# The last expert stage: rows split into 16-bit halves before the scatter, and tiles loaded by a transposing DMA

## The chip, the cores and the metric

The kernel runs on one core of a Trainium2 chip. The metric is the time of one execution on the device in microseconds (us). The kernel before takes 2514.39 us, the median of 3 runs (2511.84 to 2517.56).

PE is TensorE, DVE VectorE, ACT ScalarE, POOL GpSimd, SP SyncE (here it only issues DMAs). PEld is PE's weight load, which overlaps its products.

## The reference, cut to what matters

A decoder of two layers on 32 sequences of 128 rows of 128 numbers. The change touches only the last step of the second layer, a mixture of 64 experts, each with 128 hidden units, of which every row takes 4:

```python
xf = x.reshape(-1, d)                       # 4096 rows of 128, normalised
sel = jax.nn.sigmoid(xf @ expert_sel.T)     # 64 scores a row
sel_val, sel_idx = jax.lax.top_k(sel, 4)
gates = gates.at[jnp.arange(N)[:, None], sel_idx].set(sel_val)
h = jnp.einsum('nd,kde->nke', xf, keys)
scores = jax.nn.relu(h) * gates[:, :, None]
out = jnp.einsum('nke,kev->nv', scores, values)   # added to x
```

The kernel does not compute all 64 experts for each row. It copies each row to the 4 experts that it chose, and works only on those copies.

## The kernel before, in words

The last stage is `layer1_experts` (line 1804), written engine by engine: each engine has its own program, and semaphores tie them. It works in two halves of 16 sequences. The order of one half:

1. **Routing.** DVE normalises the rows (`centre`, L1973, into `xn`), PE multiplies them with the selection weights, ACT takes the sigmoid (L2176), DVE finds the four best (`choose`) and numbers the copies so that those of one expert stand next to each other in slots, filled up to tiles of 128 slots (`addresses`, L2021 to 2042). `slot` is the number of a copy's slot; `address` is the same number with its bits permuted, so that slot p of tile j of a group of four tiles is row 4p+j of the group. That order lets one partition's four rows lie side by side in DRAM.
2. **Scatter.** POOL writes each row four times into the DRAM buffer `slots_in`, with an indirect DMA for each sequence and choice: 64 for a half, of 128 rows of 512 bytes (L1940).
3. **Product loop.** A half has 128 tiles of 128 slots, in 32 groups of four, in 8 turns of four groups. For each group, SP loads 256 KB into `xg` (`load`, L1907). PE turns the four tiles (`turn_tiles`, L2281, into PSUM `turned`). ACT rounds the turned rows to 16 bits (`x_high`, L2188, into `xh`), DVE subtracts to get the rest (`x_low`, L2107, into `xl`). PE multiplies with the expert's first weights in three 16-bit products a tile (`up`, L2290: high with high, low with high, high with low), 12 in a group. ACT and DVE take the rectified result apart in the same way (`h_high` L2193, `h_low` L2113), and PE multiplies with the second weights (`down`, L2300, 12 products). DVE copies out the even groups (L2120), ACT the odd ones (L2199), and ACT's queue writes them to the DRAM buffer `slots_out` (L2203). Before each `up`, PE's own program loads the four experts' numbers from a table into its registers (`experts_of`, L2305), since they address the weights.
4. **Gather and combine.** POOL gathers four result rows for each row (L1950), 16 indirect DMAs for four sequences, 128 in all; DVE multiplies them with the gates and adds them to `xres` (`combine`, L2128); SP writes the output. The first half's gathers run beside the second half's product loop, and DVE does three of the eight `combine`s at the ends of that loop's turns. The second half's 64 gathers come after everything. DVE also computes the gates, three operations at the end of each turn (L2091 to 2098).

What sets the order in the loop: PE's program is `up(r)`, then `turn_tiles(r+2)` if that is in the turn, then `down(r-1)`; after the fourth group it turns the next turn's first two groups and ends with `down(3)`. So two groups are always turned ahead. ACT and DVE follow the same scheme (`flow_turn`, L1872: second, first, third), and the last turn of a half is written out without the work for the next. `up(r)` waits for `xl` of its group and for the `hl` of the group two before, whose PSUM bank it takes. `down(r-1)` waits for its `hl`. SP loads group r when PE has turned group r-4. A half's first load waits until all of its scatters have landed.

POOL scatters both halves in one go, so the second half's rows are written while the first half's loop runs. The weights are loaded and taken apart before the loop (`high`, `low`), which PE waits for as a whole.

## Time and profile before

| | |
|---|---|
| median of 3 runs | 2514.39 us |
| the profiled execution | 2516.77 us |
| its span on the core | 2515.0 us |
| last expert stage in it | 2075 us to the end |
| product loop of the first half | 2200.36 to about 2303 us |
| product loop of the second half | 2304.63 to about 2419 us |
| granted clock of TensorE, mean | 0.812 |

All positions in the trace are us from the span's start. A busy share of an engine is an average over stages that have different limits, so the whole-kernel shares (PE 77%, DVE 68%, ACT 58%, POOL 23%) say little about this stage: the rows further down are taken from it alone. A granted clock of 0.5 is TensorE's lower level (1.2 GHz), 1.0 the higher one (2.4 GHz). "Idle before" is what an engine waited before an instruction; the name behind the arrow is what the trace holds for the releaser, and "issue" is idle time for which it shows no releaser.

### The profile page before, as it was taken

To read this page: it belongs to the slowest core of one execution; us is meant where nothing else is said; L and a number is where in the kernel's file an instruction comes from. 1 tells how busy PE (TensorE), PEld (TensorE's weight loads), DVE (VectorE), ACT (ScalarE), POOL (GpSimd) and SP (SyncE) were. 2 spreads that over 40 slices of the span, in tenths; PEclk is the share of its full clock that TensorE was granted. 3 is DMA by queue.
4 is the path that set the end of the run, shared out by engine and by line. 5 is a ranking of instruction groups with operands and counts; after the bars stand their busy time and mean duration, and the time that the engine had idled before them with its cause. 6 is when DMAs were issued, how large, how long until landed. Compare 5 with 4: busy or idle time off the path is not lost. (4 is left out here: it accounts for less than half of the span.)

```text
span 2515.0 us, 52834 instructions
## 1 busy us (share of the span) xinstructions
PE 1938.6 (77%) x16854; PEld 1511.6 (60%) x16855; DVE 1721.3 (68%) x5990; ACT 1448.7 (58%) x3664; POOL 578.1 (23%) x670
## 2 busy tenths in 40 slices
PE   4889898669999959999999947777777665088730
PEld 3666666647667748888888835555554444066620
DVE  1777776437677746666666649999999977466652
ACT  1888888139889935555555526667666651244310
POOL 1000000110100001111111112222222224773646
PEclk8999999559999979999999965656566655599875
DMA  4000000610000000000000000000000001565532
GB/s 95 6 7 5 5 6 2 248 46 10 17 12 10 2 25 1 1 0 0 0 0 0 0 12 6 4 5 4 5 4 5 2 1 44 183 210 185 183 113 56
DMA packets 92364, 95.57 MB, mean 38 GB/s; under 512 B 24338, under 2 KB 68546, under 8 KB 90178
## 3 DMA queue, kind: packets, MB, share of 16 engines
q1 hardware_dynamic: 74818, 60.31, 7.9%
q0 software_dynamic: 8192, 16.79, 2.2%
q10 hardware_dynamic: 9216, 16.78, 1.8%
q8 instruction: 67, 1.10, 0.2%
q14 instruction: 71, 0.58, 0.1%
HBM read 49.79 MB, written 44.06 MB: 37 GB/s over the span
## 5 line engine op out<-in xcount | busy, mean ns | idle before, releaser
L970 DVE TENSOR_TENSOR f_hidden_low<-f_hidden,f_hidden_high 128x512 f16<-128x512 f32 x256 | 185.7, 731 | 107.2 <-ACT f_hidden_high L1087 106.6
L1317 ACT ACTIVATE s_ex<-s_bank,s_nmx 128x128 f32<-128x128 f32 x512 | 146.4, 369 | 159.9 <-DVE s_nmx L1272 159.9
L1543 POOL TENSOR_TENSOR c_sc<-c_over,c_ex 128x512 f32<-128x512 bf16 x128 | 148.6, 1161 | 378.6 <-DVE c_over L1621 291.5
L1682 ACT ACTIVATE c_ex<-c_sc,c_nmx 128x128 f32<-128x128 f32 x512 | 163.5, 391 | 64.2 <-POOL c_sc L1543 53.4
L1083 ACT ACTIVATE f_hidden<-f_up,f_b 128x512 f32<-128x512 f32 x256 | 174.9, 683 | 22.0 <-PE f_up L1040 21.8
L1211 POOL TENSOR_TENSOR s_rstd<-s_mom,s_neghalf 128x1 f32<-128x1 f32 x128 | 70.3, 549 | 491.0 <-DVE s_mom L179 491.0
L511 ACT ACTIVATE eh<-eh,nmx 128x128 f32<-128x128 f32 x512 | 163.9, 397 | 24.8 <-DVE nmx L438 24.8
L1052 PE MATMUL f_down<-f_w_high,f_hidden_high 128*128 128x128 f16 x1024 | 175.1, 219 | 1.2 <-DVE f_hidden_low L970 1.2
L1052 PE MATMUL f_down<-f_w_low,f_hidden_high 128*128 128x128 f16 x1024 | 175.0, 219 | 0.0
L1052 PE MATMUL f_down<-f_w_high,f_hidden_low 128*128 128x128 f16 x1024 | 174.9, 219 | 0.0
L1087 ACT CAST f_hidden_high<-f_hidden 128x512 f16<-128x512 f32 x256 | 158.2, 618 | 8.1
L1769 PE MATMUL c_bank<-c_ident,c_sc 128*128 128x128 f32 x512 | 124.1, 389 | 40.7 <-POOL c_sc L1543 40.0
L1375 PE MATMUL s_bank<-s_kt,s_qt 64*128 64x128 f32 x1024 | 149.7, 287 | 0.0
L1950 POOL DMA_INDIRECT e_yg<-slots_out,e_address x128 | 123.6, 965 | 106.2 <-DMA slots_out<-e_yo 54.6
L1375 PEld LDWEIGHTS s_bank<-s_kt,s_qt 64*128 64x128 f32 x1024 | 125.0, 189 | 34.0 <-issue 34.0
L1940 POOL DMA_INDIRECT slots_in<-e_xn,e_address x128 | 127.6, 997 | 53.0 <-issue 38.7
L1606 DVE MATCH_REPLACE8 c_rest<-c_top,c_sc 128x128 f32<-128x128 f32 x512 | 135.0, 273 | 0.0
L1398 PE MATMUL s_bank<-s_va,s_pt 128*128 128x65 f32 x1024 | 128.2, 274 | 0.3 <-ACT s_pt L1323 0.3
L1398 PEld LDWEIGHTS s_bank<-s_va,s_pt 128*128 128x128 f32 x1024 | 123.5, 193 | 4.4 <-ACT s_pt L1323 0.6
L1769 PEld LDWEIGHTS c_bank<-c_ident,c_sc 128*128 128x128 f32 x512 | 86.7, 201 | 65.6 <-issue 64.8
L1597 DVE MAX8 c_top<-c_sc 128x8 f32<-128x128 f32 x512 | 111.0, 278 | 14.8 <-ACT c_sc L1675 13.2
L1323 ACT COPY s_pt<-s_bank 128x512 f32<-128x512 f32 x128 | 76.2, 596 | 74.4 <-PE s_bank L1387 74.4
(377 smaller groups left out, 5657.6 us busy)
## 6 DMA issues: line engine op xcount, KB each, us to landing
slots_in<-r_zeros SPq DMA_DIRECT2D x16, 1024.0 KB
e_xg<-slots_in SPq DMA_DIRECT2D x64, 256.0 KB, 3.1
slots_out<-e_yo ACTq DMA_DIRECT2D x64, 256.0 KB
f_w<-in_L_ffn_W SPq DMA_DIRECT2D x16, 256.0 KB, 3.0
e_staged<-in_L_ffn_keys SPq DMA_DIRECT2D x16, 256.0 KB, 3.6
e_staged<-in_L_ffn_values SPq DMA_DIRECT2D x16, 256.0 KB, 3.7
xres<-in_x SPq DMA_DIRECT2D x4, 512.0 KB, 6.1
cx<-in_ctx SPq DMA_DIRECT2D x32, 64.0 KB, 1.8
```

The costliest lines, as they stand in the source:

```text
L511: m = act.activation(eh[:, s, h * P:(h + 1) * P], eh[:, s, h * P:(h + 1) * P], ACT.Exp, bias=nmx[:, s, h:h + 1])
L970: eng.tensor_tensor(hidden_parts[1][:, n % RING, c, :], hidden[:, n % RING, c, :], hidden_parts[0][:, n % RING, c, :], ALU.subtract).then_ ...
L1052: m = pe.matmul(down[n % DOWN][:, k * P:(k + 1) * P], hidden_parts[x][:, n % RING, c, k * P:(k + 1) * P], w2_parts[w][:, n // GROUPS, c * ...
L1083: act.activation(hidden[:, n % RING, c, :], up[j % UP][:, :], func, bias=b1[:, s, c:c + 1] if b1_dram is not None else 0.0).then_inc(hidde ...
L1087: act.copy(hidden_parts[0][:, n % RING, c, :], hidden[:, n % RING, c, :]).then_inc(hidden_high, 1)
L1317: m = act.activation(ex[:, s, h * P:(h + 1) * P], bank[s][g % 2][:, h % HG * P:(h % HG + 1) * P], ACT.Exp, bias=nmx[:, s, h:h + 1])
L1375: m = pe.matmul(out[:, j * P:(j + 1) * P], qt[r, s, HG * (g % 2) + j, :], kt[r, s, :], start=False, stop=True, skip_group_check=True, tile ...
L1398: m = pe.matmul(bank[s][g % 2][:, j * (D + 1):(j + 1) * (D + 1)], pt[:, s, h * P:(h + 1) * P], va[:, s, :], start=True, stop=True)
L1543: pool.tensor_tensor(sc[:, s, g * 512:(g + 1) * 512].rearrange("p (h k) -> p h k", h=HG), over[:, s, :, :], ex[:, s, :].rearrange("p (h k) ...
L1606: m = dve.match_replace(rest[:, s, h % HG, :], top[:, s, h, :], sc[:, s, h * P:(h + 1) * P], -3.0e38)
L1682: m = act.activation(ex[:, s, h % HG * P:(h % HG + 1) * P], sc[:, s, h * P:(h + 1) * P], ACT.Exp, bias=nmx[:, s, h:h + 1])
L1769: m = pe.transpose(bank[s][g % 2][:, j * P:(j + 1) * P], sc[:, s, h * P:(h + 1) * P], ident[:, :])
```

## The change: what it does, and the diff

**Before the scatter.** A new buffer `halves` holds each normalised row as 128 16-bit high parts and 128 16-bit low parts, 512 bytes as before. ACT casts the high parts, eight sequences (1024 columns) at a time, four casts in all, between the copies of the turned rows and the sigmoid. The low parts are subtracted by POOL for the first half (two operations, after its four powers) and by DVE for the second (two operations, after `centre(3)` and ahead of `choose(2)`).

**Scatter.** POOL scatters `halves` rather than `xn`, to `slot` rather than `address`: slot p of tile j is now row 128j+p of its group, plain order. It waits for `slot` (a new semaphore, two small steps earlier in `addresses`) and for the low parts. `address` is still used for the results.

**Loop.** SP loads a group by one transposing DMA of 512 rows by 256 16-bit columns, straight into `xt2`: 128 partitions, high and low, 512 slots. `turn_tiles`, `x_high`, `x_low` and their buffers and semaphores are gone. `up` reads `xt2`. SP loads group r when `up` of group r-4 is done, since `up` is now the last reader. The loops run all eight turns, with no last turn written out (DVE's second half, with the `combine`s, is still written out).

The core of the diff:

```diff
+            for b in range(HBANKS):                     # POOL, after power(b)
+                part = slice(b * SB, (b + 1) * SB)
+                pool.wait_ge(rows_high, b + 1)
+                pool.tensor_tensor(halves[:, part, 1, :], xn[:, part, :], halves[:, part, 0, :],
+                                   ALU.subtract).then_inc(rows_low[0], 1)
             for b in range(BANKS):
-                pool.wait_ge(address_ready, b + 1)
+                pool.wait_ge(slot_ready, b + 1)
+                pool.wait_ge(rows_low[b // HBANKS], b % HBANKS + 1)
...
-                        pool.indirect_dma_start(xs, bass.IndirectOffsetOnAxis(ap=address[:, q, k:k + 1], axis=0),
-                                                xn[:, q, :], None).then_inc(scattered[b // HBANKS], 16)
+                        pool.indirect_dma_start(xs, bass.IndirectOffsetOnAxis(ap=slot[:, q, k:k + 1], axis=0),
+                                                halves[:, q, :, :].rearrange("p n d -> p (n d)"), None
+                                                ).then_inc(scattered[b // HBANKS], 16)
...
             def load(i, r):
-                sp.wait_ge(rows_ps, i * RING + (r + 1))
-                sp.dma_start(xg[:, r, :, :], rows_of(xs, i, r)).then_inc(rows_in[r], 16)
+                sp.wait_ge(up_ps, i * RING + (r + 1))
+                sp.dma_start_transpose(xt2[:, r, :, :], xs[bass.ds((i * RING + r) * (TG * P), TG * P), :]
+                                       ).then_inc(rows_in[r], 16)
...
+            for b in range(HBANKS, BANKS):              # DVE, between centre(3) and choose(2)
+                part = slice(b * SB, (b + 1) * SB)
+                dve.wait_ge(rows_high, b + 1)
+                dve.tensor_tensor(halves[:, part, 1, :], xn[:, part, :], halves[:, part, 0, :], ALU.subtract
+                                  ).then_inc(rows_low[1], 1)
...
                     turned_rows(2 * b + 1)
+                    act.copy(halves[:, b * SB:(b + 1) * SB, 0, :], xn[:, b * SB:(b + 1) * SB, :]).then_inc(rows_high, 1)
...
-            def turn_tiles(i, r):
-                pe.wait_ge(rows_in[r], i * 16 + 16)
-                pe.wait_ge(xl_ready, i * RING + (r + 1))
-                for j in range(TG):
-                    m = pe.transpose(turned[r % 2][:, j * P:(j + 1) * P], xg[:, r, j, :], ident[:, :])
-                m.then_inc(rows_ps, 1)
             def up(i, r, e):
-                pe.wait_ge(xl_ready, i * RING + (r + 1 + 2))
+                pe.wait_ge(rows_in[r], i * 16 + 16)
                 pe.wait_ge(hl_ready, i * RING + (r + 1))
                 for j in range(TG):
                     cols = slice(j * P, (j + 1) * P)
-                    for n, (w, x) in enumerate(((0, xh), (0, xl), (1, xh))):
-                        m = pe.matmul(bank[2 + r % 2][:, cols], weight(e[j], w), x[:, r % XR, cols],
+                    for n, (w, x) in enumerate(((0, 0), (0, 1), (1, 0))):
+                        m = pe.matmul(bank[2 + r % 2][:, cols], weight(e[j], w), xt2[:, r, x, cols],
                                       start=n == 0, stop=n == 2)
```

How PE's program stands in the loop, from the end of `up(0)` to the start of `up(1)`. First before (`e1_bank0` is the PSUM buffer `turned`, `e1_whose` the table of experts' numbers):

```order
L2290 MATMUL e1_bank2<-e1_xh,e1_wts 128x128
L2281 MATMUL e1_bank0<-e1_ident,e1_xg 128x128 [waits a0_xt_ps_0,a0_xn_0]
L2281 MATMUL e1_bank0<-e1_ident,e1_xg 128x128 x3
L2305 TENSOR_LOAD e1_whose
L2290 ISA [waits a0_xt_ps_3,a0_xt_ps_0]
L2290 MATMUL e1_bank3<-e1_xh,e1_wts 128x128
```

And now, the same place:

```order
L2271 MATMUL e1_bank2<-e1_xt2,e1_wts 128x128
L2286 ISA
L2286 TENSOR_LOAD e1_whose
L2267 REGISTER_ALU [waits a0_xn_3]
L2271 ISA [waits a0_xt_0]
L2271 MATMUL e1_bank3<-e1_xt2,e1_wts 128x128 x2
```

The four transposes are gone; the load of the experts' numbers now follows `up(0)` at once.

DVE's program in the second half, one turn. First before (`e1_xl` is `x_low`, `e1_hl` is `h_low`, `e1_yo` the result, `e1_same` and `e1_gate` the gates):

```order
L2113 SCALAR_TENSOR_TENSOR e1_hl<-e1_bank2,e1_hh 128x512 [waits a0_xt_0,a0_xt_ps_2]
L2107 TENSOR_TENSOR e1_xl<-e1_bank0,e1_xh 128x512 [waits a0_xt_ps_1,a0_xn_3]
L2113 SCALAR_TENSOR_TENSOR e1_hl<-e1_bank3,e1_hh 128x512 [waits a0_xt_0,a0_xt_ps_2]
L2107 TENSOR_TENSOR e1_xl<-e1_bank1,e1_xh 128x512 [waits a0_xt_ps_1,a0_xn_3]
L2120 COPY e1_yo<-e1_bank4 128x512 [waits a0_xt_3,a0_xt_0]
L2113 SCALAR_TENSOR_TENSOR e1_hl<-e1_bank2,e1_hh 128x512 [waits a0_xt_0,a0_xt_ps_2]
L2113 SCALAR_TENSOR_TENSOR e1_hl<-e1_bank3,e1_hh 128x512 [waits a0_xt_0,a0_xt_ps_2]
L2120 COPY e1_yo<-e1_bank4 128x512 [waits a0_v_ps_1,a0_xt_0]
L2107 TENSOR_TENSOR e1_xl<-e1_bank0,e1_xh 128x512 [waits a0_xt_ps_1,a0_xn_3]
L2107 TENSOR_TENSOR e1_xl<-e1_bank1,e1_xh 128x512 [waits a0_xt_ps_1,a0_xn_3]
L2091 TENSOR_TENSOR e1_same<-e1_place,e1_kept 128x512 [waits a0_var_3]
```

And now:

```order
L2113 SCALAR_TENSOR_TENSOR e1_hl<-e1_bank2,e1_hh 128x512 [waits a0_xt_1,a0_xt_ps_3]
L2113 SCALAR_TENSOR_TENSOR e1_hl<-e1_bank3,e1_hh 128x512 [waits a0_xt_1,a0_xt_ps_3]
L2120 COPY e1_yo<-e1_bank4 128x512 [waits a0_v_ps_0,a0_xt_1]
L2113 SCALAR_TENSOR_TENSOR e1_hl<-e1_bank2,e1_hh 128x512 [waits a0_xt_1,a0_xt_ps_3]
L2113 SCALAR_TENSOR_TENSOR e1_hl<-e1_bank3,e1_hh 128x512 [waits a0_xt_1,a0_xt_ps_3]
L2120 COPY e1_yo<-e1_bank4 128x512 [waits a0_v_ps_2,a0_xt_1]
L2098 TENSOR_TENSOR e1_same<-e1_place,e1_kept 128x512 [waits a0_rstd_0]
```

Four of DVE's operations a turn are gone; the rest keep their order.

## Rows read from the trace of the kernel before

**Rows 1.** four stretches of the last stage, busy us (and instructions) of each engine

```profile
core 0: us, PE busy (x) PEld busy (x) DVE busy (x) ACT busy (x) POOL busy (x), PEclk, DMA share, GB/s
...
2109.00:2197.00 88.00, 17.01 (x71) 12.80 (x71) 45.69 (x159) 22.89 (x38) 67.88 (x67) 0.50 0.43 136
2197.00:2304.00 107.00, 87.71 (x904) 70.46 (x904) 67.43 (x105) 46.73 (x82) 59.58 (x62) 0.94 0.59 201
2304.00:2420.00 116.00, 88.11 (x888) 71.70 (x888) 79.82 (x152) 44.72 (x79) 62.41 (x64) 0.88 0.57 177
2420.00:2515.00 95.00, 0.00 (x0) 0.00 (x0) 23.17 (x81) 0.00 (x0) 61.16 (x64) 0.51 0.24 64
```

**Rows 2.** the chain of waits where the product loop starts: start us, us, what

```profile
2192.56 2.22 DMA slots_in<-e_xn,e_address
...
2194.79 2.67 DMA e_xg<-slots_in
...
2200.36 1.46 PE e_bank L2290 x12
```

**Rows 3.** timeline of PE, one turn: start us, us, instruction, idle before it

```profile
2277.55 0.23 PE L2290 MATMUL e_bank<-e_xh,e_wts 128*128 128x128 f16 x1 [0.71 <-DVE e_xl L2107]
...
2280.09 0.23 PE L2290 MATMUL e_bank<-e_xh,e_wts 128*128 128x128 f16 x1 [0.77 <-issue]
...
2281.09 0.63 PE L2281 MATMUL e_bank<-e_ident,e_xg 128*128 128x128 f32 x4
...
2283.01 0.23 PE L2290 MATMUL e_bank<-e_xh,e_wts 128*128 128x128 f16 x1 [0.53 <-DVE e_hl L2113]
...
2285.83 0.23 PE L2290 MATMUL e_bank<-e_xh,e_wts 128*128 128x128 f16 x1 [0.53 <-DVE e_hl L2113]
...
2288.04 1.09 PE L2281 MATMUL e_bank<-e_ident,e_xg 128*128 128x128 f32 x8
...
2290.34 0.23 PE L2290 MATMUL e_bank<-e_xh,e_wts 128*128 128x128 f16 x1 [0.54 <-DVE e_xl L2107]
```

**Rows 4.** timeline of PE, start of the second half and its last turn's wait

```profile
2304.63 0.23 PE L2290 MATMUL e_bank<-e_xh,e_wts 128*128 128x128 f16 x1 [1.81 <-DVE e_xl L2107]
...
2411.10 0.41 PE L2300 MATMUL e_bank<-e_wts,e_hh 128*128 x2 [4.24 <-DVE e_hl L2113]
```

**Rows 5.** timeline of ACT and DVE behind an up product; DVE's combine

```profile
2271.17 0.60 ACT L2193 ACTIVATE e_hh<-e_bank 128x512 f16<-128x512 f32 x1 [1.86 <-PE e_bank L2290]
...
2271.80 0.69 DVE L2113 SCALAR_TENSOR_TENSOR e_hl<-e_bank,e_hh 128x512 f16<-128x512 f32 x1 [1.00 <-ACT e_hh L2193]
...
2280.00 0.68 DVE L2113 SCALAR_TENSOR_TENSOR e_hl<-e_bank,e_hh 128x512 f16<-128x512 f32 x1
...
2345.51 4.67 DVE L2128 SCALAR_TENSOR_TENSOR xres<-e_yg,e_gate,xres 128x128 f32<-128x128 f32 x16
```

**Rows 6.** timeline from routing to the first row scatters

```profile
2096.83 0.60 ACT L2176 ACTIVATE e_sel<-e_bank 128x512 f32<-128x512 f32 x1 [2.91 <-PE e_bank L2227]
...
2107.57 0.18 DVE L2030 TENSOR_SCALAR e_slot<-e_kept 128x32 int32<-128x32 f32 x1
...
2108.40 0.19 DVE L2040 TENSOR_TENSOR e_address<-e_slot_hi,e_slot_tile 128x32 int32<-128x32 int32 x1
...
2108.90 1.22 POOL L1940 DMA_INDIRECT slots_in<-e_xn,e_address  x1 [14.33 <-DVE e_address L2040]
...
2110.42 0.96 POOL L1940 DMA_INDIRECT slots_in<-e_xn,e_address  x1 [0.30 <-issue]
```

**Rows 7.** SP's DMA queue in the product loop, 2197 to 2420: packets, MB, share

```profile
q1 hardware_dynamic: 10657, 17.29, 25.3%
```

**Rows 8.** DMA while the bias table loads, 28.3 to 33.4 us, 256-byte pieces

```profile
q1 hardware_dynamic: 4128, 1.05, 115.4%
```

**Rows 9.** DMA while rearranged weights load, 10.6 to 15.4 us, 32-byte pieces

```profile
q1 hardware_dynamic: 4203, 0.18, 52.1%
```

**Rows 10.** GpSimd's groups by shape: a subtraction into 16 bits

```profile
L1011 POOL TENSOR_TENSOR f_w_low<-f_w,f_w_high 128x512 f16<-128x512 f32 x8 | 11.9, 1490 | 0.0
```

More of the change, by code:

```diff
@@ L1870, in rows_of, with flow_turn, flow @@
             return dram[bass.ds((i * RING + r) * (TG * P), TG * P), :].rearrange("(p j) d -> p j d", j=TG)
[L1872 removed]
+        def flow_turn(i, hidden, result):
             for r in range(RING):
[L1874 to L1876 removed]
+                hidden(i, r)
                 if r:
[L1878 to L1890 removed]
+                    result(i, r - 1)
+            result(i, RING - 1)
+        def flow(eng, h, hidden, result):
+            with eng.Fori(h * TURNS, (h + 1) * TURNS) as i:
+                flow_turn(i, hidden, result)
         @block.sync
@@ L2307, in experts_of, with turn @@
                     max_val=(E - 1) * 4 * P, skip_runtime_bounds_check_because="the table holds min(expert, 63)")[1]
-            def turn(i, last):
+            def turn(i):
                 e = {}
@@ L2325, in _ @@
                 pe.wait_ge(whose_ready, h + 1)
-                turn_tiles(h * TURNS, 0)
-                turn_tiles(h * TURNS, 1)
-                with pe.Fori(0, TURNS - 1) as i:
-                    turn(i + h * TURNS, False)
-                turn((h + 1) * TURNS - 1, True)
+                with pe.Fori(h * TURNS, (h + 1) * TURNS) as i:
+                    turn(i)
 def decoder(nc, a, scratch, out):
```

73 lines of the change are left out of this document (18 added, 55 removed).

## The prediction, as it stood before the run

> **What bounds the kernel now.** I read the stretches of the last stage first, since the whole-kernel shares mix stages. The stage has four parts in a row [rows 1]. From 2109 to 2197 POOL scatters (68 of 88 us busy) and the rest waits for it. From 2197 to 2304 and from 2304 to 2420 the product loops run, PE busy 88 of 107 and 88 of 116 us, no other engine above 80. From 2420 POOL gathers, 64 DMAs, PE idle. A scatter takes 0.96 us and 0.30 to the next [rows 6], so 64 of them some 81 us; the change leaves their number and bytes as they are, and likewise the gathers. What can move is the start of the first loop, the time of the two loops, and whether something new waits.
>
> Second, the chain of waits at the loop's start [rows 2]: the last scatter lands 2.22 us after 2192.56, the first load takes 2.67 us to 2197.46, and the first `up` starts at 2200.36. So 2.90 us go into transposing, rounding and subtracting before the first product.
>
> Third, PE's timeline of a turn [rows 3], from `up(0)` at 2277.55 to the next at 2290.34: 12.79 us. The four steps from `up` to `up` are 2.54, 2.92, 2.82 and 4.51 us. Each `up` has an idle of 0.53 to 0.77 ahead of it. The trace names DVE for most, but it had long been done: the `hl` that `up(2)` at 2283.01 waits for is that of group 0, done at 2280.68 [rows 5]. What stands there in PE's program is the load of the experts' numbers. So the loop is bound by PE and its own instruction stream, not by DVE (67 of 107 us busy).
>
> **What the transposes cost.** Their busy time is 4 + 4 + 8 a turn, 0.63 + 0.63 + 1.09 = 2.35 us. But that is not what goes. The step from `up(1)` to `up(2)` holds four transposes, `down(0)` and the numbers' load and takes 2.92; the step from `up(2)` to `up(3)` holds the same without transposes and takes 2.82 [rows 3]. So there four transposes cost 0.10 us: the products behind them come faster, as PE's program has run ahead. Step by step:
> - `up(0)` to `up(1)`, 2.54 now. `up` takes about 1.14, then the load of the numbers with its gap of 0.53: 1.7. Saves 0.84.
> - `up(1)` to `up(2)`: from 2.92 to 2.82. Saves 0.10.
> - `up(2)` to `up(3)`: the same, 2.82.
> - `up(3)` to the next `up(0)`, 4.51 now, with eight transposes between `down(2)` and `down(3)`. They cover a wait: `hl` is ready 0.60 + 0.69 us and hops, about 1.35 us, after its `up` ends [rows 5], at +1.5 for PE, while `down(2)` is done after 1.10. New: `up` 1.11, wait until +1.5, `down(3)` 1.10, gap 0.54: 4.25. Saves 0.26.
>
> Sum 1.20 a turn, so about 11.6 us instead of 12.8. Seven turns from 2200.36 to 2290.34 took 12.85 each, and from 2290.34 to the second half's first `up` at 2304.63 it is 14.3, with an idle of 1.81 for a new start [rows 3, 4]. That start vanishes, as loads of the second half need no turning.
>
> **The sum.**
> 1. Start. `slot` is ready 0.83 us before `address` (2107.57 against 2108.40) [rows 6], so the scatters start and end 0.83 earlier. The first load takes the 2.67 of now or somewhat more; I take 3.2 (below). The 2.90 behind it shrink to a hop of 0.25. Gain 0.83 - 0.55 + 2.65 = 2.9.
> 2. First half: 104.3 us from first `up` to first `up` becomes 8 x 11.65 = 93.2. Gain 11.1.
> 3. Second half: eight turns less 1.2, but the last had no transposes for a next turn: 8.6. Three turns carry a `combine` of 4.67 us on DVE [rows 5], for which PE waits (4.24 in the last) [rows 4]. DVE now has four operations of 0.68 less in a turn, and I give 0.5 for each of the three waits: 1.5. Gain 10.1.
> 4. Gathers: 64 as before, from wherever the loop ends. 0.
>
> Total 24.1. Against the profiled execution, 2516.77 (span 2515.0), that is 2492.7; that execution lies 2.4 above the median 2514.39, so in terms of the median 2490.3. I predict 2491.
>
> **What is added and why I put it at nothing.** ACT's casts, 1024 columns each, twice the 0.60 of 512 [rows 5], 1.2 us. They stand ahead of a sigmoid before which ACT was idle 2.91 [rows 6]. POOL's two subtractions: 1.49 for 512 columns [rows 10], so 3.0 each, 6 us, and POOL was idle 14.33 us before its first scatter [rows 6]. Were POOL later than `slot`, each us would go on the path. DVE's two, 1.4 us each, with waits for ACT's casts delay the second half's routing by some 4 us; queued behind them are `choose`, `regions` and the weights' low parts, needed only when the loop starts some 80 us later, and the second half's addresses, which POOL reaches after 64 scatters.
>
> The second half's scatters end at about 2192.3 + 64 x 1.26 = 2273, land 2.2 later, and with 3.2 for a load the second loop could start at 2279. The first loop now ends at 2197.4 + 93.2 = 2290.6. So 11 us are left before the scatters bind.
>
> **The transposing load, the unknown.** No row shows one. From below it is as quick as the plain load: SP's queue took 25.3% of 223 us for 17.29 MB [rows 7], 0.86 us for 256 KB. From above, if it moved 32-byte pieces (16 slots of a partition): 4203 packets took 52.1% of 4.8 us [rows 9], 0.6 ns each over all engines, so 8192 pieces 4.9 us. The nearest row is the bias table in 256-byte pieces, which is how a row's high and low half lie in DRAM: 115.4% of 5.1 us for 1.05 MB [rows 8], 1.47 us for 256 KB. I take that, 0.6 above the plain one, hence 2.67 + 0.55 for the first load. A load may be as old as three groups, 8.7 us, when its product starts, since SP issues it after `up` of the group four before. In a group of 2.91 us the engines then do 1.47 for the load, some 0.7 for the results and 0.4 for POOL's DMAs, 88%: tight, but under.
>
> The Trainium skill (DMA: Bandwidth & Descriptors, Latency and other measured facts) gives the transposing DMA an effective 261 GB/s with a non-contiguous middle dimension; an estimate from that page is 1.0 us a load, and the sum would stay.
>
> **The rivals.**
> - *A, the loads become the bound; slower.* Place: SP's queue in both loops. Above 2.91 - 0.7 - 0.4 = 1.8 us of the engines' time a load, the group takes as long as its DMAs. At 4.9 a group takes 6.0, a turn 24, and the kernel 16 x 11.2 = 179 us more, less the 5 at start and boundary: 2689. At 2.4 it takes 3.5, a turn 14, and the kernel is 19 slower less the same 5, 2529. For it: nothing in this trace transposes on its way, and DMA engines are already 0.59 busy [rows 1]. Against: 256-byte pieces ran at 1.47. Chance 15%. The Trainium skill (VectorE: DVE Perf Modes, The three transpose paths) gives 1309 ns for one 128 by 128 block by this path; were the eight blocks of a load done one behind the other at that price, an estimate by that page is 10.5 us a load and far above 2689.
> - *B, the loop doesn't get quicker.* PE's instruction stream sets every step, transposes cost 0.10 throughout as between `up(1)` and `up(2)`, and the new wait for `hl` eats that. Then the start (2.9) and the boundary (1.8) are left: 2510. For it: the 2.92 against 2.82. Against: ahead of `up(1)` the gap is the largest, 0.77, behind transposes with nothing to hide them. 13%.
> - *C, the transposes cost their whole busy time.* 2.35 a turn, 10.4; the first loop would end at 2281, just where the second's rows have landed. Gain 2.9 + 21.0 + 16.5 + 1.5 = 42: 2472. For it: PE is the busiest engine. Against: the same pair of steps. 10%.
> - *D, the clock.* PE gets less work, and a granted clock of 0.94 and 0.88 [rows 1] might fall in the loop; at the lower level PE's first `up` took 1.46 [rows 2] where it takes about 1.14 later. Eight such steps a turn cost up to 2.5 us and eat the gain twice; on half of the turns they leave only start and boundary, about 2510, on all of them 2530. 5%.
>
> **How the numbers follow.** The forecast has 57%, A 15, B 13, C 10, D 5. The forecast's own range, with 0.5 to 1.9 us a turn, is 2478 to 2504. For 8 in 10 I add B and C and the near part of A: 2469 to 2522. About 0.2%, 5 us, is what a measurement of this kernel can tell from no change. Faster: forecast, C and most of B, 78%. Same: the rest of B and D, 7%. Slower: A, 15%.
>
> **What would show it.** Right: the first `up` at about 2197.4; `up` to `up` of 1.7, 2.8, 2.8, 4.25; no idle of 1.8 between the halves; SP's queue at some 1.5 us a load; PE's waits with no DMA among the releasers. Wrong: PE waiting for `xt2` from the transposing DMA (A); steps of 2.4 and 4.5 without transposes (B); the second loop's start waiting for scatters (C); a granted clock near 0.5 within the loops (D). It would also be wrong if the scatters took longer than 1.26 us with 16-bit elements, which would go on the path 64 times.

## The result, and the profile after

| | before | after |
|---|---|---|
| median of 20 runs each | 2515.97 us | 2504.12 us |
| the profiled execution (span) | 2516.77 (2515.0) | 2502.61 (2500.8) |
| last stage begins (SP issues `number`'s load) to first `up` | 124.01 | 124.77 |
| first `up` to the end of the last `down` | 218.77 | 206.35 |
| from there to the end of the span | 95.87 | 96.11 |
| the whole last stage | 438.65 | 427.23 |

The ratio of the times is 0.9958, 95% interval 0.994 to 0.9976: faster, by 10.6 us where 24.1 were forecast. The sign held, and 2504 lies in the wide range of 2469 to 2522 and at the upper end of the forecast's own, 2478 to 2504; the size is less than half of what was forecast.

One thing about method first. The last stage begins at 2066 to 2091 us of the span in the kernels run here, although the code ahead of it is the same. The median of one run per kernel therefore says little. All comparisons below are taken from SP's issue of the load of `number`, the first work of the last stage (the expectations call it "the experts' numbers are sent"), which is 2076.35 before and 2073.57 after. Seen like that the change gains 438.65 - 427.23 = 11.4 us.

The stretches of the stage after, as in [rows 1]:

```profile
core 0: us, PE busy (x) PEld busy (x) DVE busy (x) ACT busy (x) POOL busy (x), PEclk, DMA share, GB/s
...
2109.00:2197.00 88.00, 15.50 (x70) 11.36 (x70) 46.60 (x155) 24.78 (x40) 67.90 (x67) 0.52 0.43 136
2197.00:2304.00 107.00, 82.59 (x817) 64.14 (x817) 49.65 (x75) 29.77 (x51) 62.30 (x64) 0.85 0.78 208
2304.00:2410.00 106.00, 74.29 (x720) 57.48 (x719) 62.65 (x131) 27.19 (x46) 60.21 (x64) 0.79 0.75 191
```

In the loops ACT and DVE are relieved (in the first stretch 46.7 to 29.8 us, 67.4 to 49.7), the DMA engines are busier (0.59 to 0.78), and PE is still the busiest, with three tenths of the time idle in the second half. The granted clock fell, from 0.94 and 0.88 to 0.85 and 0.79. The chain of waits at the loop's start, to be put beside [rows 2]:

```profile
2191.83 2.22 DMA slots_in<-e_halves,e_slot
2194.06 4.07 DMA e_xt<-slots_in
2198.34 1.46 PE e_bank L2271 x12
```

The 2.90 us between load and first product are down to 0.21, but the load takes 4.07 instead of 2.67. Part of that 1.40 may lie in the issue. SP's program for four loads in a row, first after, then before:

```profile
2194.06 5.36 SPq L1900 DMA_TRANSPOSE e_xt<-slots_in  x4
```

```profile
2194.79 1.79 SPq L1907 DMA_DIRECT2D e_xg<-slots_in  x4
```

That is 1.34 us for one transposing load and 0.45 for a plain one. PE's idle times in one turn, to be put beside [rows 3]; the instruction is the first of its group, L2271 an `up`, L2281 a `down`:

```profile
2235.97 1.28 PE L2271 MATMUL e_bank<-e_xt,e_wts 128*128 128x128 f16 x12 [0.98 <-issue]
2237.83 1.46 PE L2271 MATMUL e_bank<-e_xt,e_wts 128*128 128x128 f16 x12 [0.59 <-issue]
2240.67 1.09 PE L2271 MATMUL e_bank<-e_xt,e_wts 128*128 128x128 f16 x12 [0.22 <-issue]
2243.47 1.11 PE L2271 MATMUL e_bank<-e_xt,e_wts 128*128 128x128 f16 x12 [0.44 <-issue]
2246.16 0.35 PE L2281 MATMUL e_bank<-e_wts,e_hh 128*128 x2 [0.31 <-DVE e_hl L2113]
2248.41 0.78 PE L2271 MATMUL e_bank<-e_xt,e_wts 128*128 128x128 f16 x8 [1.07 <-issue]
```

The steps are 1.86, 2.84, 2.80 and 4.94 us, a turn 12.44. The gap ahead of a turn's `up(0)` is about 1.0 in the whole loop; before it was 0.71 and 0.54 in [rows 3] and 0.7 to 0.9 in most turns. None of the gaps names a DMA. Between the halves nothing happens any more:

```profile
2295.86 0.35 PE L2281 MATMUL e_bank<-e_wts,e_hh 128*128 x2 [0.31 <-DVE e_hl L2113]
2297.96 1.28 PE L2271 MATMUL e_bank<-e_xt,e_wts 128*128 128x128 f16 x11 [0.91 <-issue]
2341.20 0.41 PE L2281 MATMUL e_bank<-e_wts,e_hh 128*128 x2 [2.51 <-DVE e_hl L2113]
...
2368.73 0.41 PE L2281 MATMUL e_bank<-e_wts,e_hh 128*128 x2 [2.50 <-DVE e_hl L2113]
```

2297.96 is the second half's first `up`; the 1.81 of [rows 4] is a usual gap now. The three waits behind a `combine` are 2.51, 2.50 and 2.11 us; before they were 2.77, 4.00 and 4.24, of which [rows 4] has the last.

### The profile page after: what moved, and what is told of

Its sections match the earlier page's. It is cut to its first block and busy times, and to the rows that moved or that the text cites. A ratio compares the mean times of both kernels' runs of the same rounds, so it can differ in the third digit from the quotient of the medians.

```text
span 2500.8 us, 51968 instructions
## 1 busy us (share of the span) xinstructions
PE 1910.3 (76%) x16598; PEld 1484.1 (59%) x16599; DVE 1686.5 (67%) x5928; ACT 1418.0 (57%) x3604; POOL 584.9 (23%) x672
## 3 DMA queue, kind: packets, MB, share of 16 engines
q8 instruction: 64, 1.05, 0.2%
HBM read 33.01 MB, written 44.06 MB: 31 GB/s over the span
## 5 line engine op out<-in xcount | busy, mean ns | idle before, releaser
L2271 PE MATMUL e_bank<-e_xt,e_wts 128*128 128x128 f16 x768 | 79.6, 260 | 92.6 <-DMA e_xt<-slots_in 58.2
L1940 POOL DMA_INDIRECT slots_in<-e_halves,e_slot x128 | 129.7, 1014 | 49.2 <-issue 38.7
L2271 PEld LDWEIGHTS e_bank<-e_xt,e_wts 128*128 x768 | 62.0, 112 | 110.7 <-issue 105.2
```

The costliest lines, as they stand in the source:

```text
L1940: pool.indirect_dma_start(xs, bass.IndirectOffsetOnAxis(ap=slot[:, q, k:k + 1], axis=0), halves[:, q, :, :].rearrange("p n d -> p (n d)"), ...
L2271: m = pe.matmul(bank[2 + r % 2][:, cols], weight(e[j], w), xt2[:, r, x, cols], start=n == 0, stop=n == 2)
```

## The experiments

Two measures serve for all of them: the **stage**, first `up` product to last `down` product, and the two **halves**, from ACT's first ReLU of `hh` to its 33rd and from there to the 64th (in the trace of the kernel before 104.05 and 110.37 us, after 99.54 and 102.59). Six kernels whose loop is that of the kernel after, or turned out to run like it (the kernel after itself, and the runs below with plain loads, with dummy transposes, with POOL's subtractions left out or held back, and with the old places), had stages of 205.4 to 206.9 us, first halves of 98.8 to 99.5 and second halves of 102.2 to 103.3: differences of 1 us say nothing. Most runs below are one execution each, and so is the one trace of the kernel before.

### Is it the loads? (no)

`dma_start_transpose` replaced by a plain load of the same bytes; the operands are then in another layout than the products need, so the results are not the reference's.

```diff
-    sp.dma_start_transpose(xt2[:, r, :, :], xs[...])
+    sp.dma_start(xt2[:, r, :, :], xs[...].rearrange("(p j) d -> p (j d)", j=TG)...)
```

> The changed kernel, but each group's 256 KB are loaded by a plain DMA into the same buffer and not transposed, so the products work on rows in the wrong layout. Theory P (a turn's 12.4 us are PE's own instruction stream: number loads, register steps, the branch): the turns stay at 12.3 to 12.5 us, with the step from up(3) to the next up(0) still 4.8; only the first load gets shorter, 2.7 instead of 4.07 us, and the kernel is about 1.4 us quicker than the changed one. Rival Q (the transposing loads, with the DMA engines 0.8 busy, slow the loop): a turn falls below 12.1 us, toward 11.65, and the kernel gains 6 to 12 us on the changed one.

Measured: 2505.79 us, stage 205.82, turns of 12.2 to 12.7. The first load took 2.68 us, not 4.07. SP's queue from 2197 to 2410, first of the kernel after, then with plain loads:

```profile
q1 hardware_dynamic: 68069, 17.30, 40.4%
```

```profile
q1 hardware_dynamic: 10800, 17.57, 27.7%
```

So a transposing load of 256 KB takes 0.404 x 213 / 66 = 1.30 us of the 16 engines, a plain one 0.88, and the loop feels none of it. Rival A falls, and so does the account that the transposing loads' traffic took the missing gain.

### What holds the turn? PE's instruction stream

Fixed expert numbers in place of those loaded: no load of numbers, no address steps. The products take the wrong experts' weights.

```diff
-    return packed[:, bass.ds(v + k * P, P)]
+    return packed[:, v + k * P:v + k * P + P]
-    return nc.values_load_multi_w_load_instructions(whose[...], engines=[PE], ...)[1]
+    return [j * 4 * P for j in range(TG)]
```

> The changed kernel with the expert numbers as constants: no number load and no register steps in PE's loop, so every tile is multiplied with the weights of experts 0 to 3. Theory P: the idle of 0.44 to 0.97 us ahead of each up goes and 12 products take 0.7 instead of 1.1 us, and a turn falls to 9 to 10.5 us, the wait for hl growing to about 0.8 us. With 10 us a turn the first loop would end about when the second half's rows have landed, so the kernel gains 25 to 40 us on the changed one. Rivals Q and R (the granted clock of 0.86 against 1.0 sets the pace): the turn stays within 0.5 us of 12.4.

Measured: 2463.41 us, a little more gain than expected, and turns a little under the expected 9 us. A turn of the first half takes 8.9 us (`up(0)` at 2242.52 and 2251.41), and what holds it is another thing, the chain from `up` over ACT and DVE to `down`; these are PE's waits in that turn:

```profile
2244.92 0.28 PE L2281 MATMUL e_bank<-e_wts,e_hh 128*128 128x128 f16 x2 [0.23 <-DVE e_hl L2113]
2246.80 0.28 PE L2281 MATMUL e_bank<-e_wts,e_hh 128*128 128x128 f16 x2 [1.04 <-DVE e_hl L2113]
2250.73 0.28 PE L2281 MATMUL e_bank<-e_wts,e_hh 128*128 128x128 f16 x2 [1.75 <-DVE e_hl L2113]
```

So choosing the weights at run time costs at least 3.5 us of 12.4; the run does not tell the loads of numbers from the address steps. From 2235 to 2260 the same DMAs ran at 1.12 of the engines' time (0.78 in the kernel after), and the loads still did not stop the first half.

### Do the transposes cost anything in PE's stream? (no)

The kernel after, with the 16 transposes a turn put back as dummies.

```diff
+            def extra(i, r):
+                for j in range(TG):
+                    pe.transpose(turned[r % 2][:, j * P:(j + 1) * P], xn[:, j, :], ident[:, :])
...
                     up(i, r, e[r])
+                    if r + 2 < RING:
+                        extra(i, r + 2)
                     if r:
                         down(i, r - 1, e[r - 1])
+                extra(i, 0)
+                extra(i, 1)
```

> The kernel after with 16 transposes a turn put back on PE at their old places, four behind each group of up products, from tiles that nobody needs into banks that nobody reads, with no wait and no signal; the output is unchanged. It asks what the transposes themselves cost in PE's stream. Theory P (PE's stream of products, number loads and address steps holds the turn of 12.4 us, and the transposes of before lay mostly in time in which PE's sequencer was occupied or a result was awaited): the turn rises by 0.0 to 0.2 us, to 12.4-12.6, the whole by at most 2 us. Rival (the transposes are what the change saved): 16 x about 0.029 us = 0.46 us a turn come back, the turn is 12.8-12.9 as before, the whole is 6 to 8 us longer than the kernel after, 2509-2511.

Measured: 2504.38 us, stage 205.44, halves 98.77 and 102.40: no cost above the spread. PE's timeline of a turn shows why; L2292 are the transposes:

```profile
2238.98 1.09 PE L2271 MATMUL e_bank<-e_xt,e_wts 128*128 128x128 f16 x12 [0.95 <-issue]
2239.91 0.61 PE L2292 MATMUL e_bank<-e_ident,e_xn 128*128 128x128 f32 x4
2240.85 1.09 PE L2271 MATMUL e_bank<-e_xt,e_wts 128*128 128x128 f16 x12 [0.33 <-issue]
...
2243.66 1.09 PE L2271 MATMUL e_bank<-e_xt,e_wts 128*128 128x128 f16 x12 [0.44 <-DVE e_hl L2113]
```

The step from `up(0)` to `up(1)` is 1.87 us with four transposes in it and 1.86 without; only the idle ahead of `up(1)` shrinks, from 0.59 to 0.33. The transposes ran in time in which PE was idle anyway, ahead of the next products. The other way round, in the kernel before without its transposes (their signals kept as bare increments, rows converted from stale tiles, so results are wrong):

```diff
-                for j in range(TG):
-                    m = pe.transpose(turned[r % 2][...], xg[:, r, j, :], ident[:, :])
-                m.then_inc(rows_ps, 1)
+                pe.sem_inc(rows_ps, 1)
```

> The kernel before, with the 16 transposes a turn left out of PE's program (PE signals at once, the casts and subtractions of the rows run on whatever the buffer holds). Plain loads, no new work ahead of the scatter. Theory P: the turn falls from 12.85 to about 12.4, as in the changed kernel, and the steps become 1.9, 2.8, 2.8 and 4.8. Rival Q: without the transposing loads it falls further, to 11.65. Rival S (DVE and ACT behind the products hold the turn once PE is lighter, and the changed kernel gained because their work went too): the turn stays above 12.6 here.

Measured: 2513.65 us, stage 218.52 (before 218.77), halves 105.55 and 108.76 (before 104.05 and 110.37, together 0.1 more). The first half's turns were 12.4 to 13.3 us, where about 12.4 was expected. That looked like nothing saved, but the bare increments have a price of their own, so they were measured: the kernel after with one increment at each of the four places.

> The kernel after with one bare semaphore increment of PE at each of the four places of a turn at which the transposes' waits and signals stood before; output unchanged. It is the control for the run of before without transposes, whose turn was 13.0-13.2 us with such increments in it. If a bare increment costs PE's stream what a dispatched instruction costs (0.05 us or less), the turn stays at 12.4-12.5 and that run's longer turn has another cause (ScalarE's and VectorE's work on the next rows). If the increments flush or stall the stream, each costs 0.1 to 0.2 us, the turn is 12.9-13.2, and that run says nothing on the transposes.

Measured: stage 209.3, halves 101.10 and 103.98, so 2.95 us for 64 increments, 0.05 each (the run's 2523.46 us is a late start of the stage, at 2091.09). If the increments cost as much in the kernel before, removing its transposes saves 0.1 + 2.95, some 3 us of the stage: nothing in the first half and 3 in the second.

### Then what did the kernel before lose?

Three kernels put its parts back into the kernel after, one more at a time, all on tiles nobody reads. First the conversions on ACT and DVE alone (four copies and four subtractions a turn):

```diff
                 hidden(i, r)
+                if r + 2 < RING:
+                    rows(i, r + 2, r + 1)        # ACT: copy, DVE: subtraction
                 if r:
                     result(i, r - 1)
+            rows(i, 0, RING - 1)
+            rows(i, 1, RING)
             result(i, RING - 1)
```

> The kernel after with ScalarE's four copies and VectorE's four subtractions a turn put back at the places where before converted the rows, from tiles that nobody needs into tiles that nobody reads; PE waits for none of them, and nothing is left out. The products' stage (first up product to last down product) was 218.8 us before and 206.4 after, and 16 transposes a turn put back alone left it at 205.4. Theory S (the conversions occupied ScalarE and VectorE ahead of the results of the hidden layer, so PE waited longer for hl): the stage rises by 8 to 12 us, the turn from 12.4 to 12.8-12.9. Rival W (it was PE's own wait for the converted rows ahead of a turn's first product, the chain transposes - copy - subtraction - product, that held before): the stage rises by 0 to 3 us, the turn stays at 12.4-12.6.

then PE's wait for them (`pe.wait_ge(junk2, i * RING + (r + 1))` ahead of each `up`):

> The kernel after with the copies and subtractions on unused tiles put back (as in the run with these alone, stage 209.8 us) and, new, PE's wait for each subtraction ahead of the group of up products that needed it before; no transposes on PE, nothing is left out. Theory W (the wait for the converted rows at a turn's first product is most of what before lost): the stage rises by a further 3 to 8 us, to 213-218. Rival T (neither alone matters; what before lost comes only when the conversions also wait for transposes that stand late in PE's stream): the stage stays at 209-211.

then the transposes, for which ACT's copies now wait:

> As the run before it, with the 16 transposes a turn as well, at their old places, from unused tiles; ScalarE's copies now wait for them. It has all that the loop of before did, with the new load and its new layout; nothing is left out. If the loop's parts account for the whole: the stage is 217-220 us (before: 218.8), and what it is above the run before it is the price of the transposes with what waits for them. Rival: it stays at 215 us or less, and some of the 12.4 us came from the smaller count of HBM reads or from the loads themselves.

| kernel | first half | second half |
|---|---|---|
| after | 99.54 | 102.59 |
| + conversions | 99.05 | 106.47 |
| + PE's wait for them | 100.57 | 107.39 |
| + transposes that are waited for | 100.94 | 108.63 |
| before | 104.05 | 110.37 |

Their stages were 209.75, 212.17 and 213.77 us (each also contains the wait of the last `down`, so the halves are the better measure). The first lies between its two expectations, 3.4 above after in all; the second falls 0.8 short of the lower end of its own; the third stays at what its rival said, not at before's 218.8. In the first half the conversions cost nothing and PE's wait for them 1.5. In the second half the conversions cost 3.9, and the place is the `combine`. The other steps of the table, 0.4 to 1.2 us, are about the spread of a half and not shown one by one. DVE's timeline behind a `combine`, first with the conversions (L2118), then in the kernel after:

```profile
2333.35 4.65 DVE L2141 SCALAR_TENSOR_TENSOR xres<-e_yg,e_gate,xres 128x128 f32<-128x128 f32 x16
2337.92 0.68 DVE L2126 SCALAR_TENSOR_TENSOR e_hl<-e_bank,e_hh 128x512 f16<-128x512 f32 x1
2338.52 0.68 DVE L2118 TENSOR_TENSOR e_jl<-e_bank,e_jh 128x512 f16<-128x512 f32 x1
2339.12 0.68 DVE L2126 SCALAR_TENSOR_TENSOR e_hl<-e_bank,e_hh 128x512 f16<-128x512 f32 x1
2339.72 0.68 DVE L2118 TENSOR_TENSOR e_jl<-e_bank,e_jh 128x512 f16<-128x512 f32 x1
```

```profile
2335.92 4.41 DVE L2128 SCALAR_TENSOR_TENSOR xres<-e_yg,e_gate,xres 128x128 f32<-128x128 f32 x15
2340.24 1.28 DVE L2113 SCALAR_TENSOR_TENSOR e_hl<-e_bank,e_hh 128x512 f16<-128x512 f32 x2
```

After the 4.7 us of a `combine` DVE has a backlog and works it off in order; every subtraction in it stands in front of an `hl` for which PE waits. PE's waits behind the three `combine` are 4.02, 3.71 and 3.23 us with the conversions, 11.0 together as before; without they are 7.1. The difference is the 3.9.

The last kernel of the row still misses 104.05 + 110.37 - 100.94 - 108.63 = 4.85 us. 2.0 of it is the restart between the halves: the turn that spans it takes 14.50 us before and 12.48 there, since these kernels' loop does not stop. The remaining 2.8 is open; no run isolates it. The rival that the stage stays under 215 us named the loads, but the loads as such made no difference in the run with plain ones. That the wait for the rows also counts in the kernel before was tried by issuing the transposes of the next turn's groups 0 and 1 ahead of `down(2)`:

> The kernel before with the transposes of the next turn's groups 0 and 1 issued on PE ahead of down(2) instead of behind it; nothing is left out. Rival W: the converted rows are then there when up(0) of the next turn is reached, its wait for the row's low half (0.6 us in most turns of before) goes, and the turn falls from 12.85 to 12.3-12.5, the stage from 218.8 to 210-214 us. Theory S: the conversions are still done, ahead of as many results; the turn stays at 12.7-12.9, the stage at 217-219.

Measured: stage 216.26, halves 102.68 and 109.34, 2.5 us less, which lies between the two expectations, and PE still waited for `xl` in 6 places from 2212 to 2290 (5.6 us in all, before 4.6). The edit did not remove the wait it was meant to remove, so it is inconclusive on it.

### Why did the start not come earlier?

The forecast had the first scatter 0.83 us earlier; it came 0.59 later (32.55 us after the stage's begin before, 33.14 after). The second is steady, 33.0 to 33.3 in the other kernels with this start; for the old start three traces have 32.55, 32.56 and 33.01. POOL and DVE in the kernel after:

```profile
2091.76 4.39 POOL L1933 TENSOR_TENSOR e_halves<-e_xn,e_halves 128x1024 f16<-128x1024 f32 x2
...
2093.07 1.10 DVE L1993 TENSOR_SCALAR e_mine<-e_rest 128x512 bf16<-128x512 f32 x1
...
2095.29 0.95 DVE L2000 TENSOR_TENSOR e_earlier<-e_earlier,e_in_bank 128x64 bf16<-128x64 bf16 x1
...
2106.71 1.22 POOL L1940 DMA_INDIRECT slots_in<-e_halves,e_slot  x1 [10.55 <-DVE e_slot L2032]
```

DVE's two steps lie on the routing chain and take 1.10 and 0.95 us beside POOL's subtractions. The same without the subtractions (the first half's low halves are zero):

```diff
-                pool.tensor_tensor(halves[:, part, 1, :], xn[:, part, :], halves[:, part, 0, :],
-                                   ALU.subtract).then_inc(rows_low[0], 1)
+                pool.memset(halves[:, part, 1, 0:1], 0.0).then_inc(rows_low[0], 1)
```

> The kernel after without GpSimd's two subtractions that make the low halves of the first half's rows; the low halves are zero there instead, set long before, so that part of the computation is left out. It asks why the first scatter came 0.59 us later than before, where 0.83 us earlier was forecast. Theory: VectorE's two operations of the routing that run beside those subtractions take longer (0.43 to 1.10 us and 0.23 to 0.95 us). Then they are back at about 0.43 and 0.23 us, and the first scatter is issued at 31.6-31.9 us after the experts' numbers are sent, 1.3 to 1.5 us earlier than in the kernel after (33.14). Rival (another cause, as the order of the routing's steps itself): it stays at 33.0-33.2.

```profile
2092.95 0.43 DVE L1993 TENSOR_SCALAR e_mine<-e_rest 128x512 bf16<-128x512 f32 x1
...
2094.48 0.23 DVE L2000 TENSOR_TENSOR e_earlier<-e_earlier,e_in_bank 128x64 bf16<-128x64 bf16 x1
...
2104.69 0.18 DVE L2032 TENSOR_SCALAR e_slot<-e_kept 128x32 int32<-128x32 f32 x1
```

Measured: 0.43 and 0.23 us, first scatter at 31.65, 1.5 us earlier, and 0.9 earlier than before, as the forecast had it. The theory holds: in the kernel after, DVE's step ends each time just after POOL's, 2094.17 against the first subtraction's end near 2093.95, and 2096.24 against 2096.15. By the Trainium skill (SBUF — State Buffer, SBUF: two separate sides) VectorE and GpSimd share a pair of ports that one instruction holds for its whole length while the other blocks; on VectorE's side this holds for instructions in a 2-port mode or with two inputs from SBUF. The trace agrees: the two steps that took longer end with a subtraction, while the reduction between them took 1.05 us beside POOL and 1.03 without. Held back until DVE has done the second `e_mine`, with nothing left out:

```diff
+                pool.wait_ge(mine_ready, HBANKS)
                 pool.tensor_tensor(halves[:, part, 1, :], xn[:, part, :], halves[:, part, 0, :], ...
```

> The kernel after, with GpSimd's two subtractions held back until VectorE has done the first steps of the routing beside which they ran. Nothing is left out. Theory (these steps took 0.7 us longer each because GpSimd ran beside them): they are back near 0.43 and 0.23 us; the first scatter is issued up to 1.4 us earlier than in the kernel after (31.7-32.2 us after the experts' numbers are sent, instead of 33.14), unless the subtractions now slow later steps of the chain by as much; the whole is then 1 to 1.5 us shorter. Rival: GpSimd has the scatters' addresses and the subtractions in one queue, so what is held back stands ahead of the first scatter: it comes at 33 us or later, up to 3 us later.

Measured: first scatter at 32.90, only 0.24 earlier. The expectation of 31.7 to 32.2 missed, by what it had named as an exception, later steps of the chain that are slowed instead:

```profile
2093.70 1.26 DVE L2001 TENSOR_TENSOR e_earlier<-e_earlier,e_in_bank 128x64 bf16<-128x64 bf16 x1
2095.44 0.15 DVE L2050 COPY e_count<-e_bank 64x1 f32<-64x1 f32 x1 [0.48 <-PE e_bank L2235]
2095.63 1.36 DVE L2052 TENSOR_SCALAR e_filled<-e_edges,e_count 64x32 f32<-64x32 f32 x1
```

The slow `e_earlier` cost nothing, since DVE then waits for PE in any case (0.48 us here, 1.52 in the kernel after). The delay is `e_filled`, 0.23 us in the kernel after and 1.36 here: it ends at 2096.99, when POOL's second subtraction does (2096.95). The whole stage took 426.69 instead of 427.23 (2500.16 us, ratio to before 0.9938, 0.9913 to 0.9964, which overlaps after's interval).

The 64 scatters also took 85.12 us instead of 83.66. Is it the new order of places? The kernel after, scattering to the old places (`address`):

> The kernel after, scattering to the rows' places of before (address) instead of the new ones (slot), so that rows meet other results than their own: part of the computation is wrong in order, not in amount. It asks why the 64 scatters of the first half took 85.1 us instead of 83.7. Theory: the new places, which lie next to each other for neighbouring tokens of an expert in another order, make the writes slower: then 64 scatters take 83.5-84.0 us here. Rival (the addresses don't matter; the traffic beside them does, or it is chance between runs): 84.2-85.8, as in the four variants of the kernel after that have been run. The turns of the loop are as in the kernel after, 12.3-12.5 us, under either.

Measured: 84.45 us, as the rival had it. Twelve other kernels with 16-bit rows had 83.2 to 86.1, one 87.5, kernels that scatter as before 83.07 to 84.13. The usual step from scatter to scatter is the same, 1.26 to 1.27; the difference is single longer ones, and one of them is plain, the ninth scatter of the kernel after:

```profile
2116.71 1.23 DVE L2085 TENSOR_TENSOR e_halves<-e_xn,e_halves 128x1024 f16<-128x1024 f32 x1 [1.71 <-ACT e_halves L2169]
2117.25 1.52 POOL L1940 DMA_INDIRECT slots_in<-e_halves,e_slot  x1 [0.30 <-issue]
2119.08 0.96 POOL L1940 DMA_INDIRECT slots_in<-e_halves,e_slot  x1 [0.30 <-issue]
```

It takes 1.52 us beside DVE's subtraction for the second half's rows, 0.56 more than the next. The places are not shown to be the cause, and what lengthens the others is open.

### Versions that take the limits away

One load of 16 numbers a turn instead of four of 4:

> The changed kernel, computing the same, with one load of 16 expert numbers at the start of each turn in place of four loads of 4. Theory P: three of the four gaps of 0.4 to 0.9 us ahead of an up go (about 0.45 us each, the loads' part), a turn falls by 1.2 to 1.6 us to about 11.0, and the kernel gains 16 to 24 us on the changed one, 1.1 to 1.4% on the kernel before. Rivals Q and R: nothing changes, ratio to the kernel before 0.996.

Measured: 2505.09 us, ratio 0.9959 (0.9933 to 0.9986), stage 206.78. PE's waits in a turn:

```profile
2239.50 2.74 PE L2272 MATMUL e_bank<-e_xt,e_wts 128*128 128x128 f16 x24 [1.99 <-issue]
2242.73 0.41 PE L2282 MATMUL e_bank<-e_wts,e_hh 128*128 x2 [0.49 <-DVE e_hl L2114]
2249.16 0.35 PE L2282 MATMUL e_bank<-e_wts,e_hh 128*128 x2 [0.62 <-DVE e_hl L2114]
```

The gaps ahead of `up(1)` to `up(3)` went, the one of `up(0)` grew to 1.99, and with `up` closer behind `up`, `hl` is late for `down`. The expectation missed, and the waits say what to try: `down` two groups behind `up` (order up0 up1 up2 down0 up3 down1 down2 down3, `hh` from four banks).

```diff
-                    if r:
-                        down(i, r - 1, e[r - 1])
+                    if r > 1:
+                        down(i, r - 2, e[r - 2])
+                down(i, RING - 2, e[RING - 2])
                 down(i, RING - 1, e[RING - 1])
...
```

> The kernel after with another order of PE's groups in a turn: up0 up1 up2 down0 up3 down1 down2 down3, so that each group of down products stands two groups behind the up products whose result it takes (four banks hold these instead of two). Nothing is left out. Theory P (number loads and address steps of PE's stream hold the turn, and only the wait for the result ahead of the last down group, 0.31 us, comes on top): the turn is shorter by 0.2 to 0.4 us, 12.0-12.2, the whole shorter than the kernel after by 3 to 6 us, 2498-2501. Rival (the chain from up over ScalarE and VectorE to down holds the loop as a whole, 1.5 us each time): more than 0.4 us a turn, over 7 us in all. Rival (PE's stream alone, the wait being a filled gap): nothing, 2504.

Measured: 2497.66 us, ratio 0.9933 (0.99 to 0.9966), halves 96.41 and 94.79, stage 196.36. The first half gains 0.39 us a turn, as the theory had it. The second gains 7.8, so the stage gains 10.0, which only the rival with over 7 us had: PE's waits behind two of the `combine` fell from 2.5 us to 1.3, and the third is gone. So the wait for `hl` holds the loop too, not PE's stream alone. With the single load of 16 as well:

> The same order of groups as in the run before it, and one load of 16 numbers at the head of a turn instead of four loads of 4. Nothing is left out. With the old order the single load took nothing off (12.5-12.7 us a turn): the gaps ahead of up1, up2 and up3 went, and waits for the result ahead of down groups came, 0.5 us each. Theory: both hold the turn, one behind the other, so taking both away gives what neither gives alone: 4 x 0.2-0.3 us off, turn 11.4-11.8, and 11 to 15 us off the whole, 2489-2493. Rival (a load's cost goes by its numbers, 16 at the head cost what four times 4 cost): the turn stays that of the run before, 12.0-12.2, 2498-2501.

Measured: 2487.44 us, a little below the expected 2489 to 2493, ratio 0.9881 (0.985 to 0.9913), halves 93.16 and 89.72, stage 188.09. Together the two edits give more than either alone. And with POOL's subtractions held back:

> The kernel after with three edits: down products two groups behind the up products, one load of 16 numbers a turn, and GpSimd's subtractions held back until VectorE's first routing steps are done. Nothing is left out. The first two together had the products' stage at 188.1 us instead of 206.4 (ratio to before 0.988), the third took 0.24 us off the first scatter's time and 0.5 us off the whole from the experts' numbers to the end. Theory (they add up): stage 187-190 us, whole from the experts' numbers to the end 407.5-408.5, ratio to before 0.985 to 0.990. Rival (the gain of those two is partly a draw of their run): stage 192-198 us, ratio 0.990 to 0.993.

Measured, as the theory had it: 2484.45 us, ratio 0.9864, 0.9834 to 0.9893, so with the change three times the gain of the change alone. Stage 187.72, whole last stage 407.63 us (after 427.23). PE's groups of waits from 2212 to 2290 are down to one, where the load of the numbers stands:

```profile
L2274 PE MATMUL e_bank<-e_xt,e_wts 128*128 128x128 f16 x331 | 33.4, 274 | 13.0 <-issue 13.0
L2284 PE MATMUL e_bank<-e_wts,e_hh 128*128 x224 | 31.6, 239 | 1.0
```

## Why the prediction was right or wrong, point by point

- **The sign, and that the loads stay hidden: right.** No wait of PE in the loop names a load. The price taken for one, 1.47 us of the engines, was 1.30; it was borrowed from another kind of transfer, so that it came so near is in part luck. Rival A's mechanism did not come up.
- **"What stands there in PE's program is the load of the experts' numbers; the loop is bound by PE and its own instruction stream": right in the main**, shown by the fixed numbers, 12.4 to 8.9 us a turn. But the wait for `hl` stands close behind: shortening the stream alone gave nothing with one load of 16, and the other order of groups gave 0.39 a turn.
- **The step that failed: the price of the transposes.** The forecast had 1.20 us a turn, 0.84 of it between `up(0)` and `up(1)` and 0.26 behind `up(3)`, so 11.1 for the first half. It is 104.27 to 99.62, 4.65 us: seven turns at 12.79 on average (by ACT's ReLUs) became 12.43, 0.36 each, and the restart between the halves gave the other 2.0. The step `up(0)` to `up(1)` went to 1.86 and not 1.7, and from a usual 2.40 and not 2.54; the last step, 4.51 forecast to fall to 4.25, is 4.8 to 4.9, and it was 4.7 to 4.8 in most turns of before. What the new steps lack is in their gaps: the forecast took 0.53 and 0.54 of idle ahead of `up(1)` and `up(0)`, and without transposes they are 0.5 to 0.8 and 0.9 to 1.1 in the first half's turns. The turn in [rows 3] has the longest first and the shortest last step of the first half. Behind this is a cause: having found that the instruction stream sets the pace, the forecast still took the transposes' own time out of it. Put back, they cost 0. Rival B, "PE's instruction stream sets every step", had this mechanism; its 2510 counted a gain at the start that did not come and no gain behind the `combine`.
- **What the gain then was.** Of the 12.3 us of the two halves, 3.4 are DVE's and ACT's work behind `combine`, 2.4 PE's wait for the converted rows, 1.6 the transposes as something to wait for, 2.0 the restart, 2.8 open (differences of the table above, each from one profile; the 1.6 is not clear of the spread).
- **The second half**: forecast 10.1, measured 218.77 - 206.35 - 4.65 = 7.8. Here the term "0.5 for each of the three waits" was too small: they fell by 3.9 together, 1.3 each. The turns without a `combine` gave 0.2 (12.84 to 12.61 on average) instead of 1.2.
- **The start**: forecast 2.9 earlier, measured 0.76 later. The term for the hop was right (0.21 against 0.25). The first scatter was 1.42 worse than forecast, the 64 scatters 1.46, the first load 0.87 (4.07 us against 3.2). The step that failed behind the first of these is "POOL's two subtractions ... and POOL was idle": idle was POOL, but not the port that DVE needed. DVE's subtractions, also put at nothing, cost 0.56 at the ninth scatter. The 0.76 is one pair of traces: the ten kernels here with the start of the kernel after had their first `up` 123.3 to 127.3 us after the stage's begin, and the two with the start of before 124.0 and 124.9.
- **The gathers**: forecast 0, measured 0.24 more.
- **Rival D, the clock.** Its premise came, as the granted clock fell by 0.09 in both halves; its price did not. Two turns of the kernel after at different clocks:

```profile
2223.41:2235.97 12.56, 9.13 (x97) 6.70 (x97) 6.01 (x10) 3.56 (x6) 9.55 (x10) 1.00 0.78 219
2273.31:2285.68 12.37, 10.07 (x96) 8.27 (x97) 5.87 (x10) 3.56 (x6) 1.50 (x2) 0.72 0.65 180
```

At a granted clock of 0.72 the turn was no longer than at 1.00. PE was busy 10.07 us instead of 9.13, so the lower clock filled its gaps, another sign of what sets the pace.

## What to carry to other kernels

If an engine idles with "issue" ahead of its groups while it is the busiest one, its instruction stream may be the limit, and work taken off it may be worth nothing, as here: put the work back as a dummy, or cut the loads of numbers, before pricing it by its busy time. Look instead for what others wait for, here a queue in order on DVE behind a long `combine`. Read a step from the mean of all turns, not from one. An idle engine is not free if its work slows another, as POOL's subtractions slowed DVE's steps.

## What the runs showed of the hardware

- Choosing weights by registers costs PE at least 3.5 of 12.4 us a turn, 96 products with 16 loaded numbers, and with a load of 16 numbers at once the gap there is 1.8 to 2.6 us in the turns of the loop.
- A bare semaphore increment in PE's stream costs 0.05 us.
- A transposing DMA of 256 KB took 1.30 us of the 16 engines (plain 0.88), 4.07 to 4.50 us from issue to landing of a half's first one in the kernels whose chain shows it (plain 2.68), and 1.34 us of SP's program (plain 0.45). With 256 KB in 1.30 us it moved some 200 GB/s. The Trainium skill gives it an effective 261 GB/s with a non-contiguous middle dimension (DMA: Bandwidth & Descriptors, Latency and other measured facts); here the measured number is lower, and it decides.
- A DVE step of 0.43 us took 1.10 beside a GpSimd subtraction, steps of 0.23 took 0.95 to 1.36.
